# A metaformer block with a graph router: the row to mend is fetched and stored one step later by GpSimd

### What is the reference?

```python
h = (x_flat @ W_gat).reshape(M, HEADS, NUM_EXPERTS)
e = leaky_relu(a_src[src] + a_dst[dst], negative_slope=0.2)
e_max = segment_max(e, dst, num_segments=M)
ee = exp(e - e_max[dst])
denom = segment_sum(ee, dst, num_segments=M)
alpha = ee / (denom[dst] + 1e-16)
msg = h[src] * alpha[:, :, None]
agg = segment_sum(msg, dst, num_segments=M) + b_gat
# agg -> LayerNorm -> mean over heads -> top 2 of 4 experts -> softmax -> mix of the experts' outputs
```

### What does the change do?

The row to mend of step k-1 is no longer fetched and stored within step k but within step k+1. `fetch_fix(k-2)` and `store_fix(k-2)` now stand in POOL's halves of step k, and `mend(k-2)` with its exponential in the halves u = 1 of DVE and ACT. `chain_runs(k-1)` and `carries(k-1)` stay where they were. Since two steps' numbers and carries are now alive at once, `fix_i` has two columns and `cprev` two copies, taken by the step's parity. The rows `fixs` and `fixo` stay single: `mend(k)` now waits until the row of step k-1 is stored. The waits of `chain_runs` are moved by one step. The buffers that are declared behind `cprev` in the same part of memory (`tnT_in`, `y_new`, `agg`, `rows_g` and others) begin 96 bytes later in each partition, the size of one copy.

The diff, with the lines around each edit cut:

```diff
--- before.py
+++ after.py
@@ -180,7 +180,7 @@
         fix_f = sb("fix_f", [P, 4])
-        fix_i = sb("fix_i", [P, 1], I32)
+        fix_i = sb("fix_i", [P, 2], I32)
         carry = sb("carry", [P, 3, HEADS])
@@ -260,7 +260,7 @@
         chain_e = sb("chain_e", [HEADS, 2, P], F32, edge)
-        cprev = sb("cprev", [P, ST], F32, edge)
+        cprev = sb("cprev", [P, 2, ST], F32, edge)
         fixs = sb("fixs", [P, ST], F32, edge)
@@ -644,7 +644,7 @@
                     if some(k):
-                        carries(k - 1)
+                        carries(k - 1, 1 - b)
                 sp.wait_ge(state_ready, 2 * k + u + 1)
@@ -656,11 +656,11 @@
-            def carries(k):
+            def carries(k, b):
                 sp.wait_ge(chain_ready, k + 1)
...
                 sp.wait_ge(chain_stored, 16 * (k + 1))
-                put(cprev[:, :], chain_d, cprev_loaded)
+                put(cprev[:, b], chain_d, cprev_loaded)
@@ -691,7 +691,7 @@
             tail = halves_of_steps(sp, lambda: sp.value_load(cnti[0:1, 1:2], min_val=FIRST_PAIRS, max_val=MAX_PAIRS - 2), half)
-            carries(tail + 1)
+            carries(tail + 1, 1)
             for u in (0, 1):
@@ -845,15 +845,15 @@
-            def fetch_fix(k):
+            def fetch_fix(k, b):
                 pool.wait_ge(fix_placed, k + 1)
                 pool.nop(nofuse=True)
-                gather(fixs[:, :], state_d, fix_i[:, :], fix_got, EDGES - 1)
-
-            def store_fix(k):
+                gather(fixs[:, :], state_d, fix_i[:, b:b + 1], fix_got, EDGES - 1)
+
+            def store_fix(k, b):
                 pool.wait_ge(fix_ready, k + 1)
                 pool.nop(nofuse=True)
-                scatter(state_d, fix_i[:, :], fixo[:, :], fix_stored, EDGES - 1)
+                scatter(state_d, fix_i[:, b:b + 1], fixo[:, :], fix_stored, EDGES - 1)
@@ -872,11 +872,11 @@
                         trip(t)
-                if some(k):
+                if not isinstance(k, int) or k > 1:
                     if u == 0:
-                        fetch_fix(k - 1)
+                        fetch_fix(k - 2, b)
                     else:
-                        store_fix(k - 1)
+                        store_fix(k - 2, b)
                 if (j, u) == BLOCKS_AT:
@@ -887,8 +887,9 @@
             tail = halves_of_steps(pool, lambda: (pool.wait_ge(counted, 1), pool.value_load(cnti[0:1, 1:2], min_val=FIRST_PAIRS, max_val=MAX_PAIRS - 2))[1], half)
-            fetch_fix(tail + 1)
-            store_fix(tail + 1)
+            for b in (0, 1):
+                fetch_fix(tail + b, b)
+                store_fix(tail + b, b)
             pool.wait_ge(fix_stored, 16 * (tail + 2))
@@ -1237,12 +1238,13 @@
                         chain_exponentials(k - 1)
-                    else:
-                        fix_exponentials(k - 1)
+                    elif not isinstance(k, int) or k > 1:
+                        fix_exponentials(k - 2)
                 edge_exponentials(k, u)
...
             tail = halves_of_steps(act, lambda: act.value_load(cnti[0:1, 1:2], min_val=FIRST_PAIRS, max_val=MAX_PAIRS - 2), half)
+            fix_exponentials(tail)
             chain_exponentials(tail + 1)
@@ -1949,7 +1951,7 @@
-            def chain_runs(k):
+            def chain_runs(k, b):
@@ -1958,11 +1960,11 @@
                 dve.tensor_tensor(fix_f[:, 2:3], fix_f[:, 0:1], fix_f[:, 1:2], ALU.add)
-                if some(k):
-                    dve.wait_ge(fix_stored, 16 * k)
+                if not isinstance(k, int) or k > 1:
+                    dve.wait_ge(fix_stored, 16 * (k - 1))
                 dve.tensor_scalar(fix_f[:, 3:4], fix_f[:, 1:2], 0.0, SKIP, ALU.is_equal, ALU.mult)
                 flush()
-                dve.tensor_tensor(fix_i[:, :], fix_f[:, 2:3], fix_f[:, 3:4], ALU.add).then_inc(fix_placed, 1)
+                dve.tensor_tensor(fix_i[:, b:b + 1], fix_f[:, 2:3], fix_f[:, 3:4], ALU.add).then_inc(fix_placed, 1)
                 dve.wait_ge(tails_loaded, 32 * (k + 1))
@@ -1984,11 +1986,13 @@
-            def mend(k):
-
-
-                old, add, to = (z.rearrange("p (h j) -> p h j", j=PARTS) for z in (fixs, cprev, fixo))
+            def mend(k, b):
+
+
+                old, add, to = (z.rearrange("p (h j) -> p h j", j=PARTS) for z in (fixs[:, :], cprev[:, b], fixo[:, :]))
                 dve.wait_ge(fix_got, 16 * (k + 1))
+                if some(k):
+                    dve.wait_ge(fix_stored, 16 * k)
                 dve.tensor_copy(fixe[:, 0], old[:, :, 0])
@@ -2034,9 +2038,9 @@
                     if u == 0:
-                        chain_runs(k - 1)
-                    else:
-                        mend(k - 1)
+                        chain_runs(k - 1, 1 - b)
+                    elif not isinstance(k, int) or k > 1:
+                        mend(k - 2, b)
                 edge_scans(k, u, j, pair, b)
@@ -2045,10 +2049,11 @@
             tail = halves_of_steps(dve, lambda: dve.value_load(cnti[0:1, 1:2], min_val=FIRST_PAIRS, max_val=MAX_PAIRS - 2), half)
-            chain_runs(tail + 1)
+            mend(tail, 0)
+            chain_runs(tail + 1, 1)
             dve.memset(agg_parts[:, :, :, 0], -BIG)
             dve.memset(agg_parts[:, :, :, 1:], 0.0).then_inc(agg_cleared, 1)
-            mend(tail + 1)
+            mend(tail + 1, 1)
```

### What does the profiler show before the change?

The page is one execution under the profiler, slowest core; times in us unless marked ns, Lnnn a source line. Parts: engine busy times, 40 slices in busy tenths (PEclk is TensorE's granted clock), DMA queues, the critical chain, the costliest instruction groups (busy, mean ns, idle before and its releaser), DMA issues.

```text
span 3216.1 us, 21950 instructions
## 1 busy us (share of the span) xinstructions
PE 1007.5 (31%) x4867; PEld 678.2 (21%) x4867; DVE 2164.1 (67%) x4009; ACT 775.5 (24%) x1568; POOL 1287.9 (40%) x1234
## 2 busy tenths in 40 slices
PE   6777774996211029385546000000000000000000
PEld 3454553664111016254434000000000000000000
DVE  6999889999999399877779541663343133322688
ACT  4555552442110004243333000000000001000344
POOL 0000000000000577400070777777777767773760
PEclk8777666998555559687877555555555555555555
DMA  2223239921000213111121212104121101312467
GB/s 65 69 75 77 67 114 396 130 78 49 0 0 0 31 20 91 41 57 51 47 51 33 36 18 23 26 7 42 17 22 18 22 7 18 41 17 79 136 210 233
DMA packets 259507, 202.36 MB, mean 63 GB/s; under 512 B 101592, under 2 KB 207445, under 8 KB 258902
## 3 DMA queue, kind: packets, MB, share of 16 engines
q1 hardware_dynamic: 189766, 114.21, 14.1%
q0 software_dynamic: 46336, 44.61, 8.7%
q10 hardware_dynamic: 23314, 42.60, 4.0%
HBM read 94.51 MB, written 107.07 MB: 63 GB/s over the span
## 4 chain that ended last, share of the span: by engine, by line
POOL 29%; DVE 23%; PE 16%; issue 12%; DVEq 11%; DMA 5%; ACT 3%; ACTq 1%; SPq 0%; POOLq 0%
POOL sb_rows_g L769 26%; PE bank L1009 5%; DVE sb_xi L1662 5%; DVE sb_xi L1655 5%; PE bank L999 5%; DVEq L1671 4%; PE bank L925 2%; DVE sb_inv L1360 2%; DVE sb_hid_y L1495 2%; DVEq L1391 1%; PE bank L988 1%; DMA out_x<-sb_y_new 1%; DVEq L1381 1%; DVE sb_stats L1333 1%; PE bank L1006 1%
## 5 line engine op out<-in xcount | busy, mean ns | idle before, releaser
L769 POOL DMA_INDIRECT sb_rows_g<-scr_node,sb_srcs x1024 | 1082.6, 1057 | 312.0 <-issue 312.0
L1662 DVE TENSOR_TENSOR sb_xi<-sb_xi 128x512 f32<-128x512 f32 (+2 forms) x852 | 427.0, 566 | 70.7 <-ACT sb_xi L1158 57.0
L1910 DVE TENSOR_TENSOR sb_score<-sb_rows_g,sb_df 128x256 f32<-128x256 f32 x16 | 10.9, 682 | 447.9 <-DMA sb_rows_g<-scr_node,sb_srcs 447.4
L999 PE MATMUL bank<-sb_tnT_in,sb_w 128*128 128x512 f32 x512 | 244.7, 632 | 95.9 <-ACT sb_xi L1163 43.1
L1009 PE MATMUL bank<-sb_w,sb_hid_y 128*128 128x128 f32 x2048 | 262.6, 281 | 0.0
L1655 DVE TENSOR_TENSOR sb_xi<-sb_xi 128x1024 f32<-128x1024 f32 (+2 forms) x258 | 243.3, 943 | 27.9 <-ACT sb_xi L1163 10.9
L1009 PEld LDWEIGHTS bank<-sb_w,sb_hid_y 128*128 128x128 f32 x2048 | 238.2, 191 | 29.0 <-issue 29.0
L769 POOL DMA_INDIRECT sb_hid_y<-scr_level,sb_row_at x8 | 8.3, 1040 | 586.2 <-DVE sb_row_at L1419 584.0
L1656 DVE TENSOR_TENSOR sb_xi<-sb_xi 128x1024 f32<-128x1024 f32 (+2 forms) x258 | 242.7, 941 | 0.0
L1181 ACT ACTIVATE sb_hid_y<-bank,sb_b1c 128x512 f32<-128x512 f32 x256 | 164.2, 691 | 245.5 <-PE bank L999 243.8
L1204 ACT ACTIVATE sb_keep<-sb_drop 128x1280 f32<-128x1280 f32 x16 | 20.3, 1269 | 785.3 <-DVE sb_drop L1937 785.3
(11 more groups left out here) (336 smaller groups left out, 2023.9 us busy)
## 6 DMA issues: line engine op xcount, KB each, us to landing
scr_expert_out<-sb_y_new ACTq DMA_DIRECT2D x64, 512.0 KB, 3.6
sb_y_in<-scr_expert_out SPq DMA_DIRECT2D x32, 1024.0 KB, 6.9
scr_state<-sb_zeros POOLq DMA_DIRECT2D x6, 4096.0 KB, 54.3
sb_rows_g<-scr_node,sb_srcs POOLq DMA_INDIRECT x1024
scr_state<-sb_state SPq DMA_DIRECT2D x16, 768.0 KB, 3.3
scr_tnT<-sb_tnT SPq DMA_DIRECT2D x34, 256.0 KB, 2.0
sb_tnT_in<-scr_tnT ACTq DMA_DIRECT2D x34, 256.0 KB, 2.6
sb_xa<-in_x SPq DMA_DIRECT2D x64, 128.0 KB, 2.6
```

What stands on the lines that cost most here:

```text
L769: pool.indirect_dma_start(to, None, table, bass.IndirectOffsetOnAxis(ap=index, axis=0), **kw).then_inc(s, 16)
L999: pe.matmul(bank[n % 4][:, :], w1[:, e, a * P:(a + 1) * P], tnT_in[:, u], start=TR, stop=TR).then_inc(hid_psum, 1)
L1662: last = dve.tensor_tensor(vb[:, :, d, :, c], va[:, :, d, :, 0], va[:, :, d, :, 1], ALU.min if c == d else ALU.max)
```

### How fast was the old version?

| quantity | value |
|---|---|
| median of three runs | 3215.69 us |
| profiled execution, its own time | 3217.83 us |
| span of the profiled execution, first to last instruction | 3216.1 us |
| DVE busy | 2164.1 us, 67% of the span |
| POOL busy | 1287.9 us, 40% |
| PE busy | 1007.5 us, 31% |
| ACT busy | 775.5 us, 24% |
| mean DMA rate | 63 GB/s |

### Faster or slower?

Run time went down by 1.0%.

The changed kernel took 3191.96 us (median of 20 runs, 3175.24 to 3212.47). The ratio is 0.990, with a 95% interval of 0.9881 to 0.992: some 26 to 38 us less. The forecast was 31.8 us less and 3184 us.

The account below looks back on a forecast made before the run. The walk was taken as a chain of POOL's gathers, gaining only what its start moves, with H5 held by row_at. -35.2 + 4.9 - 1.5 = -31.8 us off the median 3215.69 gives 3184 us; range 3172 to 3200.

Parts of the forecast that it names:

- H5's start: On POOL, H5 starts behind find_rows once row_at comes, at 1839.0 instead of 1874.24: -35.2 us.
- the +0.9 for the sort: On DVE, gathers of H3 and H4 beside the sort slow L1656 by 0.06 us each, in all +0.9 us.
- the 2 us that the prediction allowed for the sort's end: Sign on DVE's timeline: the second list's sort ends within 2 us of 1770.
- The slower rival: 64 more gathers beside the sort each hold DVE up 1.057 us, row_at 68 us later, 3252 us; chance 0.04.
- H5 slower: H5's gathers on POOL lie beside more DVE scans, the mixture H4 had: +4.9 us, at the least 0.
- The trips: Behind the trips, the fetch of step 4 lacks POOL's 4.14 us wait for fix_i: -1.5 us, between 0 and -3.
- The end and the buffers: One more pair behind H15, hidden by SP's table store, 0, at most +2; buffers shifted 96 bytes in the mix, 0.
- the other rival: Shifted buffers slow transfers in the mix, eight turns of 2.3 us, +18, giving 3202 us; chance 0.10.
- nothing happens: H4's source numbers or buffer are not free, H4 still starts after 1770, H5 where it did: 3216 us; chance 0.05.
- all waits go: POOL's waits of 261.4 and 80.5 us both come off: 2874 us; chance 0.03.
- SP's 27.5 us did not shrink: Rival: the 27.74 us ahead of L1412 shrink by 10 us or so without gathers beside SP's transfers, 3174; chance 0.06.
- about 31 were forecast: Sign on POOL: an equal distance of about 31 us to before in every half later than H5.

Follow-up runs that it names:

- the run with the later table: Second list's work placed one half later (find_blocks and find_rows in H5 instead of H4), against the changed kernel; 3129.41 us, ratio to before 0.9713.
- the last run: Changed kernel with the second list's work placed later, POOL's store a half later still, find_rows behind H6 and H7; 3054.97 us, ratio to before 0.9478.
- The run in which H3 waits: Changed kernel with POOL made to wait for fix_i of step 0 ahead of H3, H4 following without a wait; 3187.04 us, ratio to before 0.9892.
- with H4 behind the sort: Changed kernel with POOL made to wait ahead of H4 until the second list's sort is over, H3 still early; 3218.44 us, ratio to before 0.9977.
- the one with the wider buffers: Kernel before with fix_i of two columns and cprev of two copies, only the first used, no instruction moved; 3221.71 us, ratio to before 0.9994.
- the other alone: Kernel before, fetch and store not delayed, with the second list's work placed one half later; 3223.18 us, ratio to before 0.9994.

### Why was the prediction right?

- **H5's start: forecast -35.2, read -38.9.** From the sort's end to H5 it was 103.69 us before and 67.20 after, -36.5, where the forecast's steps without the sort give -36.1 (-35.2 less the +0.9 for the sort). The rest is the sort's end, 2.4 us earlier in this trace instead of 0.9 later. The table shows that this is no effect of the change: in the seven other traces the sort ends between 697.8 and 700.6, with one to four of the halves from H3 on beside it, and in the run with the later table, where POOL does the same up to H4, it ends at 700.0. So these 2.4 us are not what the change brings, and what made the sort shorter in this one trace stays open. It also lies just outside the 2 us that the prediction allowed for the sort's end.
- **The sort beside gathers: right in its price.** Line L1656, now L1658, over the stretch of H3 and H4, in ns min/median/max:

```profile
L1658 DVE TENSOR_TENSOR sb_xi<-sb_xi x45: 420/1273/1286, 1400.0 to 1547.6; 128x1024 f32<-128x1024 f32 x27, 128x256 f32<-128x256 f32 x12, 128x512 f32<-128x512 f32 x6
```

  and from 1630 to 1692, where POOL now stands still:

```profile
L1658 DVE TENSOR_TENSOR sb_xi<-sb_xi x15: 420/1217/1220, 1664.0 to 1690.4; 128x1024 f32<-128x1024 f32 x9, 128x256 f32<-128x256 f32 x4, 128x512 f32<-128x512 f32 x2
```

  The two levels of the earlier trace rows have changed places, 0.056 us apart against the 0.06 taken. The slower rival, 0.5 us or more for each gather, is refuted: in the last run four halves lay beside the sort, about 190 gathers more than before, and its end came 2.8 us later, under 0.02 us each.
- **H5 slower: forecast +4.9, read +4.6.** The busy time of the 64 gathers of H4 (1457 to 1549) and H5 (1863 to 1956), answering to the earlier trace rows (stretch, length, DVE, POOL):

```profile
1457.00:1549.00 92.00, 2.97 (x2) 69.96 (x64) 0.83 0.31 66
1863.00:1956.00 93.00, 2.96 (x2) 71.00 (x64) 0.50 0.13 16
```

  H5 took 71.00 where it had 66.37. The run in which H3 waits has this cost too (what its gathers took above 0.945 us each is 10.6 us, 10.5 in the changed kernel), and the runs of before and with H4 behind the sort have 5.6 to 5.9: it belongs to H5 lying beside two halves' scans.
- **The trips: forecast -1.5, read -1.45.** The wait ahead of the fetch fell from 4.14 us to 2.69:

```profile
2613.76 1.03 POOL L769 DMA_INDIRECT sb_fixs<-scr_state,sb_fix_i  x1 [2.69 <-issue]
```

  It is 2.69 in the two runs that only add a wait to the changed kernel, and 4.15 in the one with the wider buffers.
- **The end and the buffers: forecast 0, read 0.** From the last gather of H15 to the first `agg` gather it is 51.1 us, with one pair more in it, against 51.7 us before. `mend(6)` took what the prediction allowed it, out of the wait that was to hide it: the last `chain_runs` now waits 2.63 us for SP's store of the table, where it waited 6.64.

```profile
2908.19 0.16 DVE L1960 TENSOR_TENSOR sb_fix_f<-sb_run_now 128x1 f32<-128x1 f32 x1 [2.63 <-DMA scr_state<-sb_state]
```

  The run with the wider buffers alone settles the other rival. The Trainium skill ("DMA: Bandwidth & Descriptors", section "How a descriptor splits into AXI transactions") says that a transfer which starts off 256 bytes also moves the bytes in front of its start; whatever that costs here, a shift of 96 bytes shows no time in the last stage, 267.1 to 267.4 us.
- **The other rivals.** The source numbers and buffers were free (H4 at 1457), so "nothing happens" is out. `find_rows` held H5 at `row_at`, so "all waits go" is out for this kernel; it comes true in part when the table is moved too. SP's 27.5 us did not shrink.
- **The time.** -38.9 + 4.6 - 1.5 = -35.8; of the rest of the -37.0, 0.6 us are the end and the others small differences of single gathers. The halves H6 to H15 came 34.4 to 36.4 us earlier, where about 31 were forecast. The medians say -31.5 (26 to 38), and that they meet the forecast's -31.8 to 0.3 us is partly luck: the trace has 5.2 us more, 3.3 of them from the sort (2.4 earlier where 0.9 later was forecast), and the first `agg` gather alone lay between 1873.0 and 1877.0 in the three traces of the kernel before and its variants. Against the predicted 3184 us, the 8 us that the median is higher are those by which the 20 runs of before lie above the three that the forecast was taken from (3223.48 against 3215.69).

### What carries over to other kernels?

Before counting the waits that a change takes away, walk the queue of the engine forward and find the next instruction that needs something late; the gain is the shift of the start of the chain that sets the end, here 37 of 342 us. When that next hold is work placed by a table, move it with the change: the two edits together brought three times what one brought, and the other alone nothing. And an uncovered wait can have another one under it, as with the later table, so a transfer that was always in time has to be priced again.

### What did the runs show of the hardware?

- **Gathers stand still beside some of DVE's instructions, and hardly the other way round.** DVE's timeline where POOL stood still, and in H5 (L1885 reads two tiles, L1887 one):

```profile
1797.33 1.98 DVE L1885 TENSOR_TENSOR sb_new<-sb_keep,sb_adw 128x1024 f32<-128x1024 f32 x1
...
1867.58 1.97 DVE L1885 TENSOR_TENSOR sb_new<-sb_keep,sb_adw 128x1024 f32<-128x1024 f32 x1
1869.63 1.22 DVE L1887 TENSOR_REDUCE sb_drop<-sb_new 128x64 f32<-128x1024 f32 x1
```

  and POOL's beside it:

```profile
1867.34 0.94 POOL L769 DMA_INDIRECT sb_rows_g<-scr_node,sb_srcs  x1 [0.30 <-issue]
1868.59 1.79 POOL L769 DMA_INDIRECT sb_rows_g<-scr_node,sb_srcs  x1 [0.30 <-issue]
1870.69 0.94 POOL L769 DMA_INDIRECT sb_rows_g<-scr_node,sb_srcs  x1 [0.31 <-issue]
```

  The gather that begins inside L1885, 0.96 us before its end, takes 1.79 us; its neighbours, one of which begins 0.24 us ahead of L1885 and one inside L1887, take 0.94. L1885 itself took 1.98 us at 1797, where POOL stood still, and 1.97 here. Over the whole trace 55 gathers began inside an L1885 and took 1.75 to 1.87 us, and 55 began inside an L1887 and took 0.94 or 0.95. The Trainium skill ("SBUF — State Buffer", section "Who interferes with whom") has an exclusive lock between the two engines; this trace agrees for a gather that comes while L1885 runs, and it shows no wait of DVE of the length of a gather: L1658 lost 0.056 us. So it is the engine that issues gathers that pays, 3.3 us over a half in which DVE stood still for 75 us (H12), and 13.2 us in H7.
- **The convolution's length varies from run to run.** POOL's wait for the edge list behind it lay between 474.8 and 505.7 us in the eight traces; the rest of the way to the first gather differs by less than 7 us. PE's work from 80 to 480, in the trace of before (length, then busy time and count of PE, and the mean granted clock in the third column from the end):

```profile
80.00:480.00 400.00, 308.53 (x1404) 204.04 (x1404) 361.89 (x756) 213.73 (x523) 0.00 (x0) 0.69 0.26 79
```

  and in the one after:

```profile
80.00:480.00 400.00, 314.38 (x1360) 209.36 (x1360) 350.74 (x735) 208.34 (x508) 0.00 (x0) 0.65 0.23 68
```

  Both means, 0.69 and 0.65 of full speed, lie between the two levels, 0.5 (1.2 GHz) and 1.0 (2.4 GHz), so a part of the stretch was granted at each; the longest convolution had the lowest mean. In the other traces it was 0.70 to 0.72 without an order that matches their lengths, so the clock is not shown to be the whole cause, and what sets it here stays open. The 27.65 us that the walk began later, against the 37.0 that it was shorter, are why a single pair of profiles said -9 us and twenty runs of each -31.5.
